# A state-space layer on one core: the loop over eight sequences written out, and each tile's small loads moved to ScalarE's queue

### What is the reference?

```python
def _L0_attn_ref(hidden_states, W_in, conv_w, conv_b, Wx, dt_ln_w, b_ln_w, c_ln_w, Wdt, dt_bias, A, D_param, W_out):
    # H = 1024, D = 2048, N = 16, K = 4, R = 64, L = 512
    u, gate = jnp.split(hidden_states @ W_in.T, 2, axis=-1)
    ...
    u = jax.nn.silu(jnp.transpose(x, (0, 2, 1)) + conv_b)      # x: causal convolution of u, 4 taps
    dt, Bm, Cm = jnp.split(u @ Wx.T, [R, R + N], axis=-1)      # each then _rmsnorm'ed
    delta = jax.nn.softplus(dt @ Wdt.T + dt_bias)
    def step(state, xs):
        d_t, B_t, C_t, u_t = xs
        dA = jnp.exp(d_t[..., None] * A)
        state = dA * state + (d_t * u_t)[..., None] * B_t[:, None, :]
        return (state, jnp.einsum('bdn,bn->bd', state, C_t))
    _, ys = jax.lax.scan(step, init, xs)
    y = jnp.swapaxes(ys, 0, 1) + u * D_param
    return (y * jax.nn.silu(gate)) @ W_out.T
```

### Which lines change?

The hardware loop over sequences becomes eight copies of its body, on every engine; the inner loop over six pairs stays. SyncE no longer issues `par`, `wdt` and `u` except for the first tile. ScalarE issues them for the next tile behind the exponentials of group 3 of the present one. On SyncE the second half of the next input, which was asked for right behind the first, is now asked for behind the end of the following tile and the store of its y.

```diff
@@ schedule, all engines @@
-            with eng.Fori(0, BATCH - 2) as b:
-                sequence(b, True, True)
-            sequence(BATCH - 2, True, False)
-            sequence(BATCH - 1, False, False)
+            for b in range(BATCH):
+                sequence(b, b < BATCH - 1, b < BATCH - 2)
@@ SyncE @@
-            def scanned(s, ps, next_small):
+            def scanned(s, ps):
                 sp.wait_ge(y_ok, 2 * ps + s + 2)
                 sp.sem_inc(sp_passed, 1)
-                if next_small is not None:
-                    load_small(s, next_small)
-                    load_u(s, ps + 1)
                 sp.dma_start(one(scr["y"], 2 * ps + s), y[:, s]).then_inc(y_st[s], 16)
...
-            def step(s, ps, pi, next_w, next_small, x_b=None):
-                scanned(s, ps, next_small)
+            def step(s, ps, pi, next_w, x_b=None):
+                scanned(s, ps)
+                if x_b is not None:
+
+                    next_xln(x_b, 1)
                 if pi is not None:
                     projected(s, pi)
...
                 if ahead_last:
                     next_xln(b + 2, 0)
-                    next_xln(b + 2, 1)
-                step(1, pair, more, 1 if ahead_last else None, DT - 1, b + 2 if ahead_last else None)
+                step(1, pair, more, 1 if ahead_last else None, b + 2 if ahead_last else None)
@@ ScalarE @@
+            def next_tile(s, ps, dt):
+
+                q = 2 * ps + s
+                act.wait_ge(y_ok, q)
+                act.wait_ge(u_st[s], 16 * (ps + 1))
+                act.dma_start(wdt[:, s].bitcast(F32), one(scr["w"], dt)[0:R + 1, :, WU:WU + P]).then_inc(wdt_ld[s], 16)
+                act.dma_start(par[:, s], one(io["par"], dt)).then_inc(par_ld[s], 16)
+                act.dma_start(u[:, s], one(scr["u"], q)).then_inc(u_ld[s], 16)
...
                 exps(q, s, 3)
+                if nxt and dt is not None:
+                    next_tile(*after(s, ps), dt)
                 if norm:
                     inverse_root(b + 1)
```

More of the change, by code:

```diff
@@ L472, in sequence @@
                     for s in range(2):
-                        step(s, PAIRS * b + i, lead(PAIRS * b + i, ahead), b, nxt=True, wo_k=split_wo(s, i))
+                        step(s, PAIRS * b + i, lead(PAIRS * b + i, ahead), b, nxt=True, wo_k=split_wo(s, i), dt=2 * i + s + 1)
                 pair = PAIRS * b + PAIRS - 2
[L475 to L478, removed]
-            with eng.Fori(0, BATCH - 2) as b:
-                sequence(b, True, True)
-            sequence(BATCH - 2, True, False)
-            sequence(BATCH - 1, False, False)
+                step(0, pair, lead(pair, ahead), b, nxt=True, dt=DT - 3)
+                step(1, pair, lead(pair, ahead), b, nxt=True, last_x=ahead, wo_k=split_wo(1, PAIRS - 2), dt=DT - 2)
+                step(0, pair + 1, lead(pair + 1, ahead_last), b, nxt=True, norm=ahead, dt=DT - 1)
+                step(1, pair + 1, lead(pair + 1, ahead_last), b, nxt=ahead, close=True, wo_k=split_wo(1, PAIRS - 1), dt=0)
+            for b in range(BATCH):
+                sequence(b, b < BATCH - 1, b < BATCH - 2)
         def after(s, ps):
@@ L616, in _ @@
             projected(1, PAIRS - 1)
-            load_small(1, 1)
-            load_u(1, 0)
             store_bc(0)
@@ L642, in sequence @@
                         pair = PAIRS * b + i
-                        step(s, pair, pair + LEAD if ahead else None, 2 * i + 4 + s, 2 * i + 2 + s)
+                        step(s, pair, pair + LEAD if ahead else None, 2 * i + 4 + s)
                 if not ahead:
@@ L647, in sequence @@
                 more = pair + LEAD if ahead else None
-                step(0, pair, more, 0 if ahead_last else None, DT - 2)
+                step(0, pair, more, 0 if ahead_last else None)
                 if ahead_last:
                     next_xln(b + 2, 0)
-                    next_xln(b + 2, 1)
-                step(1, pair, more, 1 if ahead_last else None, DT - 1, b + 2 if ahead_last else None)
+                step(1, pair, more, 1 if ahead_last else None, b + 2 if ahead_last else None)
                 pair += 1
@@ L662, in sequence @@
                     load_c(b + 1, 0)
-                scanned(0, pair, 0 if ahead else None)
+                scanned(0, pair)
                 if ahead_last:
@@ L678, in sequence @@
                         load_c(b + 1, j)
[L679 to L684, removed]
+                step(1, pair, more, 3 if ahead_last else None)
+            for b in range(BATCH):
+                sequence(b, b < BATCH - 1, b < BATCH - 2)
             for s in range(2):
@@ L719, in low_wo, with step @@
                                    ALU.subtract).then_inc(wlo_ok, 1)
-            def step(s, ps, pi, b, nxt=False, close=False, last_x=False, norm=False, ahead=False, split=False, wo_k=None):
+            def step(s, ps, pi, b, nxt=False, close=False, last_x=False, norm=False, ahead=False, split=False, wo_k=None, dt=None):
                 if ps is None:
```

### What did one profiled run look like?

How to read it: one execution, slowest core, us unless ns; L and a number is a source line. 1 busy time by engine, 2 the same in 40 slices (tenths; PEclk the granted TensorE clock), 3 DMA queues, 4 the chain that set the end, 5 groups by cost and what they waited for, 6 DMA issues and landing times. The chain is left out here.

```text
span 5076.8 us, 72866 instructions
## 1 busy us (share of the span) xinstructions
PE 4585.1 (90%) x22884; PEld 3572.1 (70%) x22884; DVE 4018.4 (79%) x3208; ACT 2669.2 (53%) x4795; POOL 3209.2 (63%) x1452
## 2 busy tenths in 40 slices
PE   8798999999899899999989999995555999998999
PEld 4476776777677677677767767774444788887998
DVE  7644999999899999999989999999997333334554
ACT  1243776677677677667767767775554111111111
POOL 1002999899899899989989989999995000000000
PEclk9998999999999999999999999996677999998999
DMA  8997334434533633543363355332112555552221
GB/s 291 349 332 280 139 139 173 179 139 147 205 139 139 232 120 139 182 174 136 139 222 135 134 196 183 133 109 94 32 36 77 158 143 149 149 143 94 83 76 73
DMA packets 387247, 785.77 MB, mean 155 GB/s; under 512 B 57649, under 2 KB 207953, under 8 KB 347634
## 3 DMA queue, kind: packets, MB, share of 16 engines
q1 hardware_dynamic: 377906, 750.60, 42.7%
q0 software_dynamic: 4608, 16.78, 1.2%
q10 hardware_dynamic: 4608, 16.78, 0.8%
HBM read 564.36 MB, written 219.69 MB: 154 GB/s over the span
## 5 line engine op out<-in xcount | busy, mean ns | idle before, releaser
L699 POOL TENSOR_TENSOR ssm_db<-ssm_du,ssm_b_all 128x1024 f32<-128x1024 f32 x1024 | 2408.0, 2383 | 61.2 <-POOL ssm_du L713 23.5
L1105 DVE TENSOR_TENSOR_SCAN ssm_da<-ssm_da,ssm_db 128x1024 f32<-128x1024 f32 x768 | 1753.4, 2283 | 46.8 <-ACT ssm_da L912 33.5
L755 PE MATMUL ssm_p_in<-early 128*128 128x512 f32 x5712 | 1449.4, 407 | 61.3 <-issue 26.7
L912 ACT ACTIVATE ssm_da<-ssm_delta,ssm_par 128x511 f32<-128x511 f32 x2048 | 1328.2, 680 | 0.0
L755 PEld LDWEIGHTS ssm_p_in<-early 128*128 128x128 f32 x5712 | 1070.9, 191 | 335.6 <-issue 105.2
L774 PE MATMUL ssm_p_y<-ssm_ident,ssm_h 128*128 128x128 f32 x8192 | 1094.9, 286 | 212.4 <-POOL ssm_h L706 188.5
L774 PEld LDWEIGHTS ssm_p_y<-ssm_ident,ssm_h 128*128 128x128 f32 x8192 | 988.0, 148 | 380.1 <-POOL ssm_h L706 244.3
L1115 DVE TENSOR_TENSOR ssm_h<-ssm_da,ssm_c_all 128x1024 f32<-128x1024 f32 x768 | 940.4, 1225 | 84.6 <-PE ssm_p_y L774 51.6
L706 POOL TENSOR_TENSOR ssm_h<-ssm_h,ssm_c_all 128x1024 f32<-128x1024 f32 x256 | 605.2, 2364 | 178.0 <-DVE ssm_h L1105 178.0
L1105 DVE TENSOR_TENSOR_SCAN ssm_h<-ssm_da,ssm_db 128x1024 f32<-128x1024 f32 x256 | 583.3, 2279 | 13.3 <-ACT ssm_da L912 13.3
L910 ACT COPY ssm_da<-ssm_reset 128x2 f32<-128x2 f32 x1024 | 168.0, 164 | 670.4 <-DVE ssm_h L1115 524.1
(11 more groups left out here) (140 smaller groups left out, 3813.8 us busy)
## 6 DMA issues: line engine op xcount, KB each, us to landing
early<-w_scratch SPq DMA_DIRECT2D x112, 2048.0 KB, 8.1
xln_scratch<-emb_xhl SPq DMA_DIRECT2D x32, 1024.0 KB, 4.9
early<-xln_scratch SPq DMA_DIRECT2D x64, 512.0 KB, 7.8
w_scratch<-early SPq DMA_DIRECT2D x16, 2048.0 KB
u_scratch<-ssm_u_new SPq DMA_DIRECT2D x128, 256.0 KB, 3.2
g_scratch<-ssm_g_new SPq DMA_DIRECT2D x128, 256.0 KB, 3.5
ssm_u<-u_scratch SPq DMA_DIRECT2D x128, 256.0 KB, 2.9
ssm_b_all<-bc_scratch SPq DMA_DIRECT2D x64, 512.0 KB, 7.3
```

The lines of the kernel that those rows point to most:

```text
L699: pool.tensor_tensor(db[:, j % DR], du[:, s:s + 1, :].to_broadcast([P, G, L]), b_all[:, G * j:G * j + G, :], ALU.mult).then_inc(db_ok, 1)
L755: mm = pe.matmul(bank[:].rearrange("p (t n) -> p t n", t=TT), w[:, s, a, at:at + P], xln[:, :, c, k, :], start=(k == 0 and n_ == 0), stop= ...
L912: a = nc.scalar.activation(da[:, j % 2, n_, 1:L], delta[:, s, 1:L], ACT.Exp, scale=par[:, s, G * j + n_:G * j + n_ + 1])
L1105: dve.tensor_tensor_scan(at.rearrange("p n l -> p (n l)"), da[:, j % 2].rearrange("p n l -> p (n l)"), db[:, j % DR].rearrange("p n l -> p ...
```

### How long did it take before?

| | before |
|---|---|
| time, median of 3 runs | 5081.46 us (5077.85 to 5081.73) |
| profiled execution, its own time | 5079.57 us |
| its span | 5076.8 us |
| TensorE busy | 4585.1 us (90%) |
| VectorE busy | 4018.4 us (79%) |
| GpSimd busy | 3209.2 us (63%) |
| ScalarE busy | 2669.2 us (53%) |
| main hardware queue (q1) | 750.60 MB, 42.7% of 16 engines' span |
| first and last product delta*u (L713) start | 438.1 and 3854.6 us |

### Did it help?

Run time went up by 0.66%.

The changed kernel takes 5115.45 us, median of 4 runs (5112.84 to 5118.30), against 5081.59 us before: a ratio of 1.0066, 95% interval 1.0049 to 1.0084. It is slower by 34 us, where 58 us less was forecast. The profiled execution took 5112.84 us, its span 5110.7.

A forecast was written before the change was run, and what follows sets the result against it. The prediction took VectorE to bound the scan, losing time only around sequence boundaries. The written-out loop's 33 us and the small loads' queue's 25 us made 58 us off 5081, so 5023 us, with 4980 to 5110 as the range.

The forecast's parts named there:

- The loop written out: At the jump back between sequences: writing the loop out removes the second boundary loss, 5 x 6.6 = 33 us.
- VectorE's whole shortfall of 6.6 us behind a boundary: Behind a sequence's end: VectorE busy 52.73 of 60 us against a steady 59.3, taken for the loop's jump.
- A queue of their own for the small loads: Around a sequence's end: small loads leave the queue behind the input; half the first loss returns, 7 x 7.1 / 2 = 25 us.
- The first loss: At a sequence's end: VectorE loses about 7.1 us while TensorE's step product waits for `par` or `wdt` behind 4 MB of input.
- The slower side: Small loads land late beside stores and weights: 112 tiles lose 1.5 us each, 168 us, some 5190 us; chance of slower 0.22.
- ScalarE's issuing: In each tile: issuing three transfers fits in the 2.20 us that ScalarE idles before group 4.

### Why was the prediction wrong?

The kernel became 34 us slower. The main cause: the small loads (`par` 8.5 KB, `wdt` 65 KB) on ScalarE's queue share the DMA engines with what SyncE sends in the same moment, and land later than when they stood at the head of SyncE's own queue. TensorE's step product stands for them, and VectorE, which bounds the scan, stands behind TensorE. With these loads put back on SyncE the changed kernel took 5041.84 us instead of 5115.45; with SyncE holding its transfers back until they had landed, 5047.88 us; with the product freed from waiting for them, 5016.61 us. So the queue move costs some 71 to 74 us, and the loop's gain of 36 us is smaller.

- **The loop written out: forecast 33 us, measured 36.** With the loop alone written out the kernel took 5042.43 against 5078.70 us. TensorE's five waits of 5.3 us at the jump back are gone, and with each of them the trace of the kernel before shows one instruction packet of 16 KB and one of 8 KB inside the wait. The Trainium skill, Runtime: NRT & Kernel Launch, section Instruction fetch mechanics, says that a taken branch to a page outside the current two-page window must fetch it before execution goes on. By that rule the stall belongs to the jump, and the trace agrees with these packets. The mechanism held; that the size came so near is in part luck. I took VectorE's whole shortfall of 6.6 us behind a boundary for the jump's, but the five tile intervals at the jump gave back 25.9 us together, 5.2 each. Another 6.3 us came from slightly shorter tiles in the middle of the first six sequences, which I had not counted.
- **A queue of their own for the small loads, forecast to give back half of the loss at the last tile of a sequence, 25 us: this step failed.** At that place nothing came back: at the last tile of the first six sequences the product waited 33.9 us for `par` before and 33.3 us after, now beside the late second half of the input. I took a queue apart from SyncE's to mean that the small loads no longer stand behind large ones. They had stood behind large ones around the end of a sequence, behind 4 MB of input and the broadcasts. In all the other tiles they were the first thing on the old queue, and stores and weights followed. Now SyncE, spared that issuing, sends its transfers earlier, beside them. From 600 to 740 us the median landing of `par` rose from 1.6 to 2.6 us and of `u` from 2.9 to 7.1 us; with SyncE holding back they were 1.7 and 2.7.
- **The first loss itself was read wrongly.** I put it down to 36.4 us of waits for `par` and 15.3 us for `wdt`, at seven boundaries. The four waits for `wdt` all lie in the last sequence, and the end of the seventh sequence lost little (its last tile took 26.8 us). Even with the product freed, the last tile interval of the first six sequences averages 32.3 us (33.6 before, 25.7 in the middle). So freeing it brought about 1.3 us a boundary, not 3.5. TensorE then waits 25.9 us, six times, for the input. How much of that is due to the later second half wasn't tried with the product freed.
- **The slower side was named by its mechanism, but with too little weight (0.22) and in the wrong place.** I spread 1.5 us over 112 tiles. In most of them 24 projection matmuls stand ahead of the product and hide most of the delay; in the middle of the first seven sequences only five tiles lost 2 to 3.3 us. The cost sits where less hides it. At the second tile of a sequence the product now waits 35.1 us in six, which took back the 26.7 us that the jump had cost there. In the last sequence, which has no projection, it waited 67.1 us already before and waits 83.8 us now; that growth of 16.7 us is nearly all that the sequence lost, from 398.1 to 415.1 us.
- **ScalarE's issuing: free, as forecast.** The kernel with the freed product still issues three transfers from ScalarE in each tile; its tiles in the middle take 25.74 us, as with the loop alone, and it is 62 us faster than before. ScalarE does ask for `par` later, by 1.6 us in the median, as `wdt` goes first and the issuing of it takes 0.9 us. That isn't the main cause either: with SyncE holding back `par` went out just as late, and with `par` asked for first the kernel took 5124.88 us.

The Trainium skill, DMA: Bandwidth & Descriptors, section Queues, rings and completion order, says that each DMA engine takes turns between the queue rows that have work, a whole packet of descriptors at a time. By that rule a small load on a row of its own waits for packets of a large load on the other row instead of going ahead of them. The trace agrees that both rows are served by turns: from 913 to 914.5 us, beside SyncE's 2 MB of weights, the engines moved 76 packets of 0.62 MB for SyncE and 75 tiny ones for ScalarE, and were busy 98.1% with SyncE's; how much goes in one turn isn't shown. In the last sequence, where 512 KB were sent just ahead of `par` on the other queue, the product started 4.38 us after `par` was asked for, and 2.11 us where not.

What stays open: five tiles in the middle of the first seven sequences took 27.7 to 29.0 us in the changed kernel instead of 25.7. In them `par` took 4.3 to 5.6 us to land, against 2.6 in the median. Why just these wasn't tried; with SyncE holding back none is left.

### What carries over to other kernels?

A second DMA queue gave a small urgent load no precedence here: it had been first in line on its old queue, and the move took that place away and freed the old queue to compete with it. Before moving it, ask what the old queue will now send in those microseconds, and whether the consumer has other work to do meanwhile. The better cure here was to ask earlier and wait later: with `wdt` asked for a tile ahead and `par` waited for at its first exponential the kernel took 5016.61 us, against 5115.45 with the queue alone. It helps in the last sequence too, where the product had waited 67.1 us from the start: that sequence fell from 398.1 to 391.8 us.

### What I had not expected of the hardware

Writing out the outer loop also shortened tiles in the middle of a sequence: every second tile went from 25.9 to 25.74 us in the first six sequences, while the seventh, always written out, had 25.74 already. The inner loop and its jump stay in both; why its tiles differ wasn't tried.

The landing of `u` rose from 2.9 to 7.1 us in the middle of a sequence, and no cost of that alone shows: with the product freed it was still 6.8 us, in the fastest kernel of all, and its middle tiles took 25.74 us.
